# ScalarE does variance and output of the norm row by row, GpSimd adds the offset, in the two spread stages

## The diff under test

Both stages get one form. GpSimd adds CB in both, ScalarE does the sum of squares in eight ACTIVATEs of 64 elements (bias: minus the mean of the row; `accum_out`: the row's sum), and the relu in eight more (scale: flag/std, bias: minus mean times that). VectorE keeps the sum of the row, the products of 128x8 and the scans. The order of the loops is shifted, so that the norm runs two pairs ahead of the scans.

```diff
+        def ln_mean(dve, y, k, name, i):
+            nc.vector.tensor_reduce(SM[k][:, 0, :], y, AX.X, ALU.add).then_inc(sem(name + " sum"), 1)
+            dve.wait_ge(sem(name + " sum"), i + 1)
+            nc.vector.tensor_scalar(SM[k][:, 0, :], SM[k][:, 0, :], -1.0 / D, None, ALU.mult).then_inc(sem(name + " mean"), 1)
+
+        def ln_variance(act, y, k, name, i):
+            act.wait_ge(sem(name + " mean"), i + 1)
+            for c in range(8):
+                ins = nc.scalar.activation(SQ[k][:, c, :], y[:, c, :], ACT.Square, bias=SM[k][:, 0, c:c + 1], accum_out=SM[k][:, 1, c:c + 1])
+                ins.then_inc(sem(name + " var"), 1)
+            act.wait_ge(sem(name + " var"), 8 * i + 8)
+            nc.scalar.activation(SM[k][:, 2, :], SM[k][:, 1, :], ACT.Ln, scale=1.0 / D, bias=col(C_EPS)).then_inc(sem(name + " log"), 1)
+            act.wait_ge(sem(name + " log"), i + 1)
+            nc.scalar.activation(SM[k][:, 3, :], SM[k][:, 2, :], ACT.Exp, scale=-0.5).then_inc(sem(name + " rstd"), 1)
+
+        def ln_offset(dve, k, name, i, last=None):
+            dve.wait_ge(sem(name + " rstd"), i + 1)
+            if last is not None:
+                nc.vector.tensor_tensor(SM[k][:, 3, :], SM[k][:, 3, :], last, ALU.mult).then_inc(sem(name + " last"), 1)
+                dve.wait_ge(sem(name + " last"), i + 1)
+            nc.vector.tensor_tensor(SM[k][:, 2, :], SM[k][:, 3, :], SM[k][:, 0, :], ALU.mult).then_inc(sem(name + " offset"), 1)
...
         def spread(name, make_z=False):
...
-                        else:
-
-                            pool.wait_ge(sem(name + " y free"), i + 1)
-                            pool.sem_inc(sem(name + " pool turn"), 1)
-                            nc.gpsimd.tensor_tensor(Y[k][:], xd, bcd(CB[:]), ALU.add).then_inc(sem(name + " y"), 1)
-                    if not make_z:
-                        pool.sem_inc(sem(name + " y free"), 2)
+
+                        pool.wait_ge(sem(name + " y free"), 8 * i + 8)
+                        pool.sem_inc(sem(name + " pool turn"), 1)
+                        nc.gpsimd.tensor_tensor(Y[k][:], xd, bcd(CB[:]), ALU.add).then_inc(sem(name + " y"), 1)
+                    pool.sem_inc(sem(name + " y free"), 16)
...
                 @block.scalar
                 def _(act):
                     load_log_exp(act)
-                    act.sem_inc(sem(name + " kept"), 2)
-                    ln_square(act, 0, name, 0)
-                    ln_rstd(act, 0, name, 0)
+
+                    def relu(i, k):
+                        act.wait_ge(sem(name + " offset"), i + 1)
+                        for c in range(8):
+                            ins = nc.scalar.activation(hrow(k, c // 2)[:, (c % 2) * D:(c % 2 + 1) * D], Y[k][:, c, :], ACT.Relu,
+                                                       scale=SM[k][:, 3, c:c + 1], bias=SM[k][:, 2, c:c + 1])
+                            ins.then_inc(sem(name + " h"), 1)
+                    ln_variance(act, Y[0], 0, name, 0)
+                    relu(0, 0)
+                    ln_variance(act, Y[1], 1, name, 1)
 
                     def body(i, r, k):
                         down = i * -1 + (NPAIR - 1)
                         if exists(i + 1):
-                            ln_square(act, 1 - k, name, i + 1)
-                            ln_rstd(act, 1 - k, name, i + 1)
+                            relu(i + 1, 1 - k)
+                            act.wait_ge(sem(name + " h"), 8 * i + 16)
+                            act.sem_inc(sem(name + " y free"), 8)
+                        if exists(i + 2):
+                            act.wait_ge(sem(name + " turned"), i + 1)
+                            ln_variance(act, Y[k], k, name, i + 2)
                         act.wait_ge(sem(name + " spread"), 4 * i + 4)
                         nc.scalar.activation(HH[:, bass.ds(down * 512, 512)], big[k][:, 0:512], ACT.Copy).then_inc(sem(name + " kept"), 1)
...
                 @block.vector
                 def _(dve):
...
+                    def centre(i, k):
+                        dve.wait_ge(sem(name + " y"), i + 1)
+                        ln_mean(dve, Y[k][:], k, name, i)
+
+                    def offset(i, k, at):
+                        ln_offset(dve, k, name, i, last=LASTF[:, bass.ds(at * 8, 8)])
...
                     def body(i, r, k):
-                        nk = 1 - k
-                        more = exists(i + 1)
                         down = i * -1 + (NPAIR - 1)
-                        if more:
-                            centre(i + 1, nk, (down - 1) * 512)
+                        if exists(i + 2):
+                            dve.wait_ge(sem(name + " h"), 8 * i + 8)
+                            centre(i + 2, k)
...
-                            if n == 0 and more:
-                                ln_var(dve, nk, name, i + 1)
-                        if more:
-                            normed(i + 1, nk, (down - 1) * 8)
-                    rounds(dve, body)
+                        if exists(i + 2):
+                            offset(i + 2, k, down - 2)
+                    rounds(dve, body, first=2, peel=2)
```

More of the change, by code:

```diff
@@ L1306, in _, with ln_relu @@
                 dve.wait_ge(q, 9)
+        def ln_mean(dve, y, k, name, i):
[17 more added lines that the diff above has]
+            nc.vector.tensor_tensor(SM[k][:, 2, :], SM[k][:, 3, :], SM[k][:, 0, :], ALU.mult).then_inc(sem(name + " offset"), 1)
+        def ln_relu(act, y, k, name, i):
+            act.wait_ge(sem(name + " offset"), i + 1)
+            for c in range(8):
+                nc.scalar.activation(hrow(k, c // 2)[:, (c % 2) * D:(c % 2 + 1) * D], y[:, c, :], ACT.Relu,
+                                     scale=SM[k][:, 3, c:c + 1], bias=SM[k][:, 2, c:c + 1]).then_inc(sem(name + " h"), 1)
         def spread(name, make_z=False):
@@ L1366, in body @@
                         if exists(i + 1):
-                            ln_square(act, 1 - k, name, i + 1)
-                            ln_rstd(act, 1 - k, name, i + 1)
+                            relu(i + 1, 1 - k)
[4 more added lines that the diff above has]
+                            ln_variance(act, Y[k], k, name, i + 2)
                         act.wait_ge(sem(name + " spread"), 4 * i + 4)
                         nc.scalar.activation(HH[:, bass.ds(down * 512, 512)], big[k][:, 0:512], ACT.Copy).then_inc(sem(name + " kept"), 1)
+                    act.wait_ge(sem(name + " h"), 8)
+                    act.sem_inc(sem(name + " y free"), 8)
                     rounds(act, body)
@@ L1375, in body @@
                     def body(i, r, k):
-                        pe.wait_ge(sem(name + " h"), i + 1)
+                        pe.wait_ge(sem(name + " h"), 8 * i + 8)
+                        if not (isinstance(i, int) and i < 2):
+                            pe.wait_ge(sem(name + " spread"), 4 * i - 4)
                         turn_rows(pe, k, i, name, PS[k])
-                    rounds(pe, body)
+                    rounds(pe, body, first=2, peel=2)
                 @block.vector
                 def _(dve):
[L1382 to L1397, removed]
+                    def centre(i, k):
+                        dve.wait_ge(sem(name + " y"), i + 1)
+                        ln_mean(dve, Y[k][:], k, name, i)
@@ L1398, in _ @@
+                    def offset(i, k, at):
+                        ln_offset(dve, k, name, i, last=LASTF[:, bass.ds(at * 8, 8)])
                     nc.vector.memset(CR[:], 0.0).then_inc(sem(name + " carry clear"), 1)
-                    centre(0, 0, (NPAIR - 1) * 512)
-                    ln_var(dve, 0, name, 0)
-                    normed(0, 0, (NPAIR - 1) * 8)
+                    for i in range(2):
+                        centre(i, i)
+                        offset(i, i, NPAIR - 1 - i)
@@ L1411, in body @@
                         dve.wait_ge(sem(f"{name} flags landed {k}"), 32 * r + 32)
-                        dve.wait_ge(sem(name + " kept"), i + 1)
+                        if not (isinstance(i, int) and i < 2):
+                            dve.wait_ge(sem(name + " kept"), i - 1)
+                        out = big[k][:, 0:512]
                         for n, h in enumerate((1, 0)):
@@ L1416, in body @@
                             o = slice((1 - h) * D, (2 - h) * D)
-                            out = big[k][q, 0:512]
-                            nc.vector.tensor_tensor_scan(out[:, ::-1], FL[k][q, ::-1], PS[k][q, ::-1], CR[q, 0:1], ALU.mult, ALU.add).then_inc(sem(name + " spread"), 1)
+                            nc.vector.tensor_tensor_scan(out[q, ::-1], FL[k][q, ::-1], PS[k][q, ::-1], CR[q, 0:1], ALU.mult, ALU.add).then_inc(sem(name + " spread"), 1)
                             dve.wait_ge(sem(name + " spread"), 4 * i + 2 * n + 1)
-                            nc.vector.tensor_copy(CR[o, 0:1], out[:, 0:1]).then_inc(sem(name + " spread"), 1)
+                            nc.vector.tensor_copy(CR[o, 0:1], out[q, 0:1]).then_inc(sem(name + " spread"), 1)
```

(8 more changed lines are left out.)

## The computation

```python
def _layernorm(x, axis=-1, eps=1e-05):
    m = jnp.mean(x, axis=axis, keepdims=True)
    v = jnp.var(x, axis=axis, keepdims=True)
    return (x - m) / jnp.sqrt(v + eps)
...
    x = x + _L1_gnn_ref(h, edge_index, L1_gnn_W, L1_gnn_gamma, L1_gnn_beta)
    h = jnp.maximum(_layernorm(x, axis=-1), 0.0)
    x = x + _L2_gnn_ref(h, src, dst, ...)        # recv = h[receivers]
    h = jnp.maximum(_layernorm(x, axis=-1), 0.0)
    x = x + _L3_gnn_ref(h, edge_attr_4, ...)     # xi = ew * (h @ W)[dst]
```

## The kernel as it stood

| | |
|---|---|
| time, median of 3 (lowest to highest) | 3312.98 us (3308.43 to 3315.58) |
| time of the profiled execution | 3308.32 us |
| its span | 3306.6 us |
| busy: PE, DVE, ACT, POOL | 1870.1, 2163.8, 900.3, 1795.9 us |
| scans of the two stages (L1418), 100 of them | 127.9 us, 1279 ns each |
| first and last copy into HH, s2 (starts) | 1226.2 and 1400.0 us |
| first and last copy into HH, s3 (starts) | 1950.6 and 2102.2 us |

### Profiler output for the unedited kernel

The page is one execution under the profiler, slowest core; times in us unless marked ns, Lnnn a source line. Parts: engine busy times, 40 slices in busy tenths (PEclk is TensorE's granted clock), DMA queues, the critical chain, the costliest instruction groups (busy, mean ns, idle before and its releaser), DMA issues. The chain is left out here.

```text
span 3306.6 us, 27197 instructions
## 1 busy us (share of the span) xinstructions
PE 1870.1 (57%) x5738; PEld 961.5 (29%) x5738; DVE 2163.8 (65%) x3520; ACT 900.3 (27%) x1538; POOL 1795.9 (54%) x2289
## 2 busy tenths in 40 slices
PE   2399999913333331134444411387787687778875
PEld 2344444401111110012222211244444233333332
DVE  7677777613333359868888878666665576666664
ACT  0000000001111112223333322233333355555553
POOL 1177777667777745055544311355553566666664
PEclk9799999955555555566666655699999799998898
DMA  2134444400000011111111100122221333333331
GB/s 55 36 94 134 127 122 120 112 18 20 19 19 21 19 25 49 56 28 33 33 32 32 32 18 20 34 58 60 59 61 52 91 95 86 93 93 94 90 90 37
DMA packets 127223, 195.85 MB, mean 59 GB/s; under 512 B 44125, under 2 KB 65104, under 8 KB 126335
## 3 DMA queue, kind: packets, MB, share of 16 engines
q1 hardware_dynamic: 78424, 157.31, 15.5%
q0 software_dynamic: 44800, 37.47, 5.6%
q10 hardware_dynamic: 3958, 0.63, 0.1%
HBM read 157.01 MB, written 66.61 MB: 68 GB/s over the span
## 5 line engine op out<-in xcount | busy, mean ns | idle before, releaser
L1120 POOL DMA_INDIRECT G<-ta,ST x400 | 429.9, 1075 | 399.5 <-ACT ST L1114 283.4
L1009 PE MATMUL ps<-big,W0S 128*128 128x512 f32 x800 | 355.0, 597 | 7.5 <-DVE big L1049 7.5
L874 ACT ACTIVATE SQ<-XC 128x512 f32<-128x512 f32 x200 | 125.5, 628 | 805.8 <-DVE XC L869 778.1
L1125 PE MATMUL ps<-ident,H 128*128 128x128 f32 x500 | 121.9, 391 | 380.3 <-DVE H L890 380.3
L1902 POOL DMA_INDIRECT out_dram<-XG,SCT x200 | 252.3, 1262 | 110.3 <-issue 58.1
L1120 POOL DMA_INDIRECT G<-tb,ST x200 | 196.8, 984 | 184.1 <-issue 141.1
L867 DVE TENSOR_REDUCE SM<-G 128x8 f32<-128x512 f32 x50 | 34.3, 685 | 398.0 <-DMA G<-ta,ST 293.8
L947 POOL DMA_INDIRECT G<-in_x_dram,ST x200 | 192.3, 962 | 163.3 <-ACT ST L914 103.0
L1136 POOL DMA_INDIRECT MG<-where_d,ST x200 | 192.0, 960 | 81.5 <-issue 60.3
L1125 PEld LDWEIGHTS ps<-ident,H 128*128 128x128 f32 x500 | 88.4, 203 | 477.7 <-DVE H L890 434.1
L955 POOL DMA_INDIRECT XG<-in_x_dram,ST x200 | 189.6, 948 | 62.7 <-issue 62.7
(11 more groups left out here) (413 smaller groups left out, 4847.0 us busy)
## 6 DMA issues: line engine op xcount, KB each, us to landing
ta<-XD SPq DMA_DIRECT2D x50, 256.0 KB, 2.1
W0S<-ew_d SPq DMA_DIRECT2D x25, 512.0 KB, 5.1
TY<-rcnt_d SPq DMA_DIRECT2D x25, 512.0 KB, 3.8
ta<-in_x_dram SPq DMA_DIRECT2D x25, 500.0 KB
tb<-in_x_dram SPq DMA_DIRECT2D x25, 500.0 KB
G<-in_x_dram SPq DMA_DIRECT2D x50, 250.0 KB
out_dram<-XG SPq DMA_DIRECT2D x50, 250.0 KB
TY<-thi_d SPq DMA_DIRECT2D x25, 256.0 KB, 3.2
```

The source lines that it names most:

```text
L1009: ins = nc.tensor.matmul(PS[2 + 2 * h + m][:], W0S[:, g, 2 * m:2 * m + 2, :].rearrange("p l o -> p (l o)"), MASKED[h][g], start=(g == 0), ...
L1120: nc.gpsimd.indirect_dma_start(G[k][:, c, :], None, table, bass.IndirectOffsetOnAxis(ap=ST[k][:, 0, c:c + 1], axis=0)).then_inc(sem(f"{nam ...
L1125: ins = nc.tensor.transpose(out[:, j * P:(j + 1) * P], hrow(k, j), ident[:])
```

## A guess before measuring

The prediction took ScalarE to bound s2 and s3 at 9.15 us a round. Growth of 46 us in s2, 68 us in s3 and about 10 us of ramp, 124 us together, gave 3440 us, range 3405 to 3480.

## Measured

Run time went up by 0.57%.

The changed kernel took 3330.82 us (median of 8 runs, 3323.30 to 3337.87) against 3312.91 us before (8 runs, 3306.12 to 3315.58). The ratio is 1.0057, 95% interval 1.0043 to 1.0072: slower by about 18 us. The profiled execution took 3334.11 us, its span is 3332.4 us. Over the whole kernel ScalarE's busy time went from 900.3 to 1143.6 us and VectorE's from 2163.8 to 2060.2 us.

A forecast was written before the change was run, and what follows sets the result against it.

The forecast's parts named there:

- the limit moves to ScalarE: In s2 and s3, VectorE paces rounds of 7.24 and 6.32 us before; afterwards ScalarE does, at 9.15 us a round.
- the cost of the pieces in a row: ScalarE's 64-element pieces in both stages: 4.27 us a round for eight squares with accumulator reads, 3.52 us for eight relus.
- the ramp: At the start of the stages, two norms ahead of the first scan make a longer ramp, about 10 us in all.
- the copy as a term of the sum: ScalarE's copy into HH adds 0.63 us to its predicted round of 9.15 us in s2 and s3.
- 46 us more: Stage s2: 24 rounds grow from 7.24 to 9.15 us each, 46 us in all.
- The other side: In s2 and s3, columns and accumulator cost little in sequence: ScalarE round about 5.4 us, kernel near 3250 us; faster 0.07.

## Afterwards

### Why the prediction was wrong in its size

**The main cause.** The norm's squares and relu, done by ScalarE in 16 pieces of 64 elements, make a round of the s3 stage 7.01 us long, where VectorE's round had been 6.32 us; over 25 rounds that is 17 of the 18.6 us that s3 grew. With eight relus cheaper by 1.48 us (columns left out) the round of s3 fell by 1.48 us, and with the squares cheaper by 0.74 us (no accumulator) by 0.74 us: the chain of these pieces, with log, exp and two small products of VectorE between exp and relu, sets the round of s3. In s2 the same work cost 20.9 us, and the offset's move to GpSimd gave 19.6 us back. The new order of the loops came with the row-by-row work and was not run alone.

**Held: the limit moves to ScalarE.** The prediction said that VectorE sets the pace before and ScalarE after, and that the kernel gets slower. In s3 ScalarE was busy 132.5 of 140 us after the change, VectorE 80.9. The longer round, though, was that of s3 alone: in s2 it was 7.24 us after as on average before.

**Failed: the cost of the pieces in a row.** The prediction took 8 x (348 + 186) ns for the squares and 8 x 440 ns for the relus, 7.8 us together and 9.15 us a round. Single durations were close (334, 187 and 427 ns measured), but adding them up was not: in these rows an instruction of ScalarE starts about 0.094 us before the one ahead of it ends, the read of the accumulator too. Squares with their reads follow each other at 0.333 us, relus at 0.333 us; either row of eight lasts 2.76 us, 5.5 us together. The round of s3 is 7.01 us, 2.14 us shorter than predicted, and that of s2 7.24 us, 1.91 us shorter. Over the 24 rounds that were counted these are 97 us of the 104 us by which the growth of the two stages (19.9 us) stayed below the predicted 124 us; the other 7 us are the ramp, below. The predicted 3440 us lie 109 us above the measured 3330.8. The trace of the kernel before had it in plain sight, in the timeline of ScalarE in a later stage:

```profile
2128.61 0.68 ACT L1769 ACTIVATE MX<-ps,cols 128x500 f32<-128x500 f32 x1 [1.11 <-PE ps L1797]
2129.18 0.58 ACT L1760 ACTIVATE big<-ps 128x500 f32<-128x500 f32 x1
2129.65 0.63 ACT L874 ACTIVATE SQ<-XC 128x512 f32<-128x512 f32 x1
```

The second starts 0.57 us after the first, which lasts 0.68; the third 0.47 us after the second, which lasts 0.58. The Trainium skill, "ScalarE: Activation LUTs", section "What ACT_TABLE_LOAD costs", states 186 ns + 0.833 ns an element, about 93 ns more for each pointer operand, and an overlap of about 93 ns back to back. For a relu of 64 elements with two columns that is, as an estimate by that page, 332 ns from one to the next; the trace agrees with 333.

**Failed in form: the copy as a term of the sum.** The prediction added the copy's 0.63 us as work of ScalarE. It is free: it stands in the gap in which ScalarE waits for VectorE's two small products between exp and relu. With the copy moved to GpSimd the round of s3 stayed at 7.02 us and 0.65 us of waiting stood in its place. The size came out right by luck, because the gap is about as long as the copy.

**Mis-sized by the same step: s2.** Predicted was 46 us more, 24 rounds of 9.15 instead of 7.24 us; measured were rounds of 7.24 us and 1.3 us more. That the stage came out even is two effects of about one size. With GpSimd's offset alone the stage shrank from 190.4 to 170.8 us; the row-by-row work then took 20.9 us back. So the two halves of the change pull against each other: the offset alone made the kernel faster, 3295.7 us (ratio 0.9951, 0.9934 to 0.9969), and ScalarE's half more than spent it. The 7.24 us before were an average of two paces: 8.33 us a round while GpSimd was at work on z (copies from 1243.0 to 1284.7 us), 6.80 us after that (1299.7 to 1381.3 us). VectorE's own add tells them apart, from 1215 to 1300 and from 1300 to 1395 us:

```profile
L864 DVE TENSOR_TENSOR Y<-XD,CB 128x512 f32<-128x512 f32 x10 | 16.5, 1652 | 0.0
```

```profile
L864 DVE TENSOR_TENSOR Y<-XD,CB 128x512 f32<-128x512 f32 x14 | 9.6, 684 | 0.0
```

In the changed kernel one of the two products in ScalarE's chain took 0.44 us in s2 instead of 0.17 us in s3; these 0.27 us are about what a round of s2 stays above that of s3 (7.24 against 7.01 us).

**The ramp** was given 10 us. The first copy did come 8.5 us later in s3 and 9.0 us later in s2, counted from GpSimd's first operation, but the norm then runs two pairs ahead and the last copies close up; beyond its 25 rounds s3 has 182.3 - 25 x 7.01 = 7.1 us, against 163.7 - 25 x 6.32 = 5.7 us before. That is 1.4 us more in s3; s2, with rounds of the same length before and after, grew by 1.3 us.

**The other side** named in the prediction, pieces that cost little in a row and a round of 5.4 us, was half right: they do overlap, and half of the accumulator's read is hidden, but the columns are paid in full, and that keeps the round of s3 above VectorE's old 6.32 us.

### What to carry to other kernels

Cost a run of small instructions by the distance from one start to the next in the timeline, not by the mean duration; compare busy time with count times mean to see an overlap at once. Split a change with two halves before timing it: here moving the add to GpSimd was worth 15 us, and moving the norm to ScalarE row by row, with the new order of the loops, then cost 35. And before work is taken off a limiting engine, see whether it stands in a gap that a hand-over to another engine leaves anyway.

### What the runs showed of the hardware

- A read of ScalarE's accumulator has a record of 187 ns but lengthened a row of squares by only 92 ns each (0.333 against 0.241 us from start to start).
- A scale or bias column costs about 92 ns on a piece of 64 elements, in a row as well as alone: two columns on 8 relus were 1.48 us.
- VectorE's product of 128x8 elements, 0.17 us alone, took 1.19 us when it began 0.09 us after a GpSimd multiply of 1.26 us (in s2, with the copy moved to GpSimd), and ended with it. With the accumulator left out, ScalarE's squares took 0.74 us less a round, but in s2 such a product in the same chain went from 0.44 to 1.18 us on average and undid that gain in full. The Trainium skill, "SBUF — State Buffer", section "SBUF: two separate sides", says that a VectorE operation with two SBUF inputs and a GpSimd operation that reads SBUF hold a shared port pair exclusively: whichever starts first has it for the whole instruction, and the other is blocked. The trace agrees, 1.19 us against 0.17.
- GpSimd copied 128x512 elements in 0.61 us, where its add of two such tiles took 1.26 us.
